# Second LayerNorm of batches 1 to 3 taken along the channels, its variances sent through DRAM for the power; weight parts requested by ScalarE

**Trace summary.** One profiled execution on the slowest core, in us unless ns is written; L12 is line 12 of the kernel. 1 busy time (PEld: TensorE's weight loads), 2 busy tenths in 40 slices (PEclk: granted clock), 3 DMA queues, 4 the chain that ended last, 5 costly groups with the idle time before them and its releaser, 6 DMA issues.

```text
span 1955.1 us, 20961 instructions
## 1 busy us (share of the span) xinstructions
PE 1855.7 (95%) x8960; PEld 880.2 (45%) x8960; DVE 801.0 (41%) x870; ACT 554.6 (28%) x651; POOL 278.4 (14%) x299
## 2 busy tenths in 40 slices
PE   1189999999999999999999999999999999999999
PEld 0144444445444444444444444444444444444444
DVE  7978779874505666511143575631210000000000
ACT  5069544524314434300002434410001221110000
POOL 4337311544310010100000110000000000000000
PEclk9999999999999999999999999999999999999999
DMA  7639666785443433433323342332232122213330
GB/s 246 238 131 326 240 240 236 266 300 169 159 151 140 145 130 141 172 111 100 129 95 121 140 172 104 133 130 94 101 129 93 59 86 86 97 62 122 129 119 32
DMA packets 76028, 287.14 MB, mean 147 GB/s; under 512 B 7200, under 2 KB 7200, under 8 KB 68768
## 3 DMA queue, kind: packets, MB, share of 16 engines
q1 hardware_dynamic: 75792, 285.77, 41.5%
q10 hardware_dynamic: 144, 0.05, 0.0%
HBM read 218.67 MB, written 67.11 MB: 146 GB/s over the span
## 4 chain that ended last, share of the span: by engine, by line
PE 92%; ACT 1%; DVE 1%; POOL 1%; issue 0%; DVEq 0%; POOLq 0%
PE accs L707 45%; PE accs L685 43%; PE front L657 1%; PE front L633 1%; PE back L666 1%; POOL W L364 0%; DVE xin L518 0%; ACT W L441 0%; DVE xh L543 0%; POOL rstd L344 0%; ACT DT L450 0%; DVE stats L497 0%; DVE xin L530 0%; ACT L450 0%; ACT L419 0%
## 5 line engine op out<-in xcount | busy, mean ns | idle before, releaser
L685 PE MATMUL accs<-XT,W 128*128 128x512 f16 x4096 | 895.7, 380 | 4.2 <-ACT XT L424 2.4
L707 PE MATMUL accs<-DT,W 128*128 128x512 f16 x4096 | 892.5, 379 | 0.0
L685 PEld LDWEIGHTS accs<-XT,W 128*128 128x128 f16 x4096 | 400.9, 98 | 478.2 <-issue 5.9
L707 PEld LDWEIGHTS accs<-DT,W 128*128 128x128 f16 x4096 | 400.1, 98 | 471.6
L450 ACT ACTIVATE DT<-accs,small 128x512 f16<-128x512 f32 x256 | 175.6, 686 | 526.9 <-PE accs L685 526.3
L578 DVE SCALAR_TENSOR_TENSOR xo<-e,tg,xo 128x512 f32<-128x512 f16 x64 | 50.1, 784 | 654.1 <-ACT e L458 654.1
L458 ACT ACTIVATE e<-accs,small 128x512 f16<-128x512 f32 x64 | 44.0, 687 | 625.2 <-PE accs L707 625.1
L567 DVE RECIPROCAL S<-front 128x512 f32<-128x512 f32 x64 | 214.3, 3349 | 0.0
L352 POOL TENSOR_TENSOR X<-X,S 128x512 f32<-128x512 f32 x64 | 78.1, 1220 | 626.9 <-DVE S L570 626.9
L553 DVE TENSOR_TENSOR front<-front,V 128x512 f32<-128x512 f32 x64 | 44.6, 697 | 233.4 <-ACT front L419 233.3
L497 DVE BATCH_NORM_STATS2 stats<-front 128x6 f32<-128x512 f32 x60 | 38.9, 689 | 203.9 <-PE front L657 203.9
(11 more groups left out here) (49 smaller groups left out, 570.3 us busy)
## 6 DMA issues: line engine op xcount, KB each, us to landing
W<-parts_dram SPq DMA_DIRECT2D x56, 2048.0 KB, 8.4
parts_dram<-W SPq DMA_DIRECT2D x64, 512.0 KB, 5.6
stage<-w_in SPq DMA_DIRECT2D x52, 512.0 KB, 5.8
xin<-x_in SPq DMA_DIRECT2D x32, 512.0 KB, 6.9
V<-vT_in SPq DMA_DIRECT2D x64, 256.0 KB, 4.2
X<-xT_in SPq DMA_DIRECT2D x64, 256.0 KB, 5.6
x_dram<-X SPq DMA_DIRECT2D x32, 512.0 KB, 4.7
xo<-x_dram SPq DMA_DIRECT2D x32, 512.0 KB, 4.0
```

Source lines behind the costliest of these rows:

```text
L685: mm = nc.tensor.matmul(acc[m % BANKS], W[:, (nb // Q) % 2, part, nb % Q, P * c:P * (c + 1)], XT[:, c, HALF * half:HALF * (half + 1)], sta ...
L707: mm = nc.tensor.matmul(acc[m % BANKS], W[:, s % 2, part, q, P * c:P * (c + 1)], DT[:, nb, HALF * half:HALF * (half + 1)], start=(nb == 0 ...
```

**Timings so far.**

- time, median of 3: 1955.81 us (1955.75 to 1955.96)
- time of the profiled execution: 1956.89 us
- its span: 1955.1 us
- TensorE matmuls busy (PE): 1855.7 us, 95%
- VectorE busy (DVE): 801.0 us, 41%
- ScalarE busy (ACT): 554.6 us, 28%
- GpSimd busy (POOL): 278.4 us, 14%
- granted TensorE clock: 1.00

**Task.**

```python
# x, ctx: (4, 1024, 1024) float32; W0: (4096, 1024), W1: (1024, 4096)
def _layernorm(x, axis=-1, eps=1e-05):
    m = jnp.mean(x, axis=axis, keepdims=True)
    v = jnp.var(x, axis=axis, keepdims=True)
    return (x - m) / jnp.sqrt(v + eps)

def _wkv(w, u, k, v):        # a recurrence over time, per channel
    def step(carry, kv_t):   # y = (A*p + E*v) / (A*q + E), p, q decay by exp(w)
        ...

def _ffn(x, W0, bias0, W1, bias1):
    X = x.astype(float16)
    D = gelu(X @ W0.T + bias0, approximate=False).astype(float16)
    return (D @ W1.T + bias1).astype(float16)

x = x + tanh(g_xattn) * _wkv(w, u, _layernorm(x), ctx)
x = x + tanh(g_ffn) * _ffn(_layernorm(x), W0, bias0, W1, bias1)
```

**Change tried.** For batches 1 to 3 the second LayerNorm no longer goes over tiles with tokens on the partitions. It works on halves of 512 tokens, with the channels on the partitions: GpSimd adds up the eight blocks of X2 as they are made (`total`), one fp32 matmul with a matrix of 1/1024 (`share`) puts the mean of each token on all partitions, VectorE subtracts it in place (8 x 128x512), ScalarE squares, VectorE adds up the squares, a second fp32 matmul gives the variance on all partitions. One row of it (512 numbers) goes to DRAM and comes back as 128x4, GpSimd takes the power there, the result goes to DRAM and comes back broadcast to 128x512, and VectorE multiplies it into XT (8 x 128x512). Batch 0 keeps its path. ScalarE requests the weight parts instead of SyncE, apart from the first and the one at the end of batch 0; loads of V are requested two slots later.

```diff
+    for h in range(2):
+        MEAN_SLOT[2 + h] = 98 + 13 * h
-        for i in range(TILES):
-            LN2_SLOT[T + i] = (at + 72 + 6 * i, at + 75 + 6 * i)
+        for h in range(2):
+            MEAN_SLOT[2 * (b + 1) + h] = at + 72 + 18 * h
...
+VAR_AFTER, DEV_AFTER, SCALE_AFTER = 6, 8, 11
+CENTRE_AT = {k + 1 + i: (half, i) for half, k in MEAN_SLOT.items() for i in range(CB // 2)}
+SCALE_AT = {k + SCALE_AFTER + i: (half, i) for half, k in MEAN_SLOT.items() for i in range(CB // 2)}
...
 # SyncE
-                    elif k % (2 * Q) == 0 and not (b == B - 1 and k == SLOTS - 2 * Q):
-                        load_parts(...)
+                    if K - 1 in VAR_AT:
+                        half = VAR_AT[K - 1]
+                        sp.wait_ge(dev_ready, half - 1)
+                        sp.dma_start(var_dram[half, 0:1], total[0:1, half % 2, :]).then_inc(var_stored, 16)
+                        sp.wait_ge(var_stored, 16 * (half - 1))
+                        sp.dma_start(tokens[:, 0, :], var_dram[half, 0].rearrange("(p k) -> p k", p=P))\
+                            .then_inc(var_landed, 16)
+                    if K - 1 in DEV_AT:
+                        half = DEV_AT[K - 1]
+                        sp.wait_ge(dev_done, half - 1)
+                        sp.dma_start(var_dram[half, 1].rearrange("(p k) -> p k", p=P), tokens[:, 1, :])\
+                            .then_inc(dev_stored, 16)
+                        sp.wait_ge(dev_stored, 16 * (half - 1))
+                        sp.dma_start(total[:, half % 2, :], var_dram[half, 1:2].to_broadcast([P, HALF]))\
+                            .then_inc(dev_landed, 16)
+                    for n in UNITS_AT.get(K - 2, ()):
+                        if n + 2 < UNITS * B:
+                            load_v(n + 2)
...
 # GpSimd, in residual(n)
+                if n >= UNITS and c:
+                    ...
+                    nc.gpsimd.tensor_tensor(total[:, half % 2, :], X2[:, n % UNITS - 1, :] if c == 1 else
+                                            total[:, half % 2, :], slot, ALU.add).then_inc(sum_done, 1)
+            def deviation(half):
+                ...
+                nc.gpsimd.tensor_tensor(tokens[:, 1, :], tokens[:, 0, :], power[:, :].to_broadcast([P, HT]), ALU.pow)\
+                    .then_inc(dev_done, 1)
 # ScalarE
+                nc.scalar.activation(front[1][:, c % 2, :], X2[:, CB * (half % 2) + c, :], ACT.Square)\
+                    .then_inc(squared, 1)
...
+                    if b and k % (2 * Q) == 0 and not (b == B - 1 and k == SLOTS - 2 * Q):
+                        load_parts(...)
 # VectorE
+            def centre(half, c):
+                ...
+                nc.vector.tensor_tensor(slot, slot, front[0][:, 0, :], ALU.subtract).then_inc(centred, 1)
+            def add_square(half, c):
+                ...
+                    nc.vector.tensor_tensor(squares, squares, front[1][:, c % 2, :], ALU.add).then_inc(added, 1)
+            def variance(half):
+                dve.wait_ge(var_done, half - 1)
+                nc.vector.tensor_scalar(total[:, half % 2, :], front[0][:, 1, :], EPS, None, ALU.add)\
+                    .then_inc(dev_ready, 1)
+            def scale(half, c):
+                ...
+                nc.vector.tensor_tensor(XT[:, c, HALF * h:HALF * (h + 1)], X2[:, CB * h + c, :],
+                                        total[:, h, :], ALU.mult).then_inc(scaled, 1)
 # TensorE
+            def means(half):
+                pe.wait_ge(sum_done, (CB - 1) * (half - 1))
+                pe.wait_ge(y_done, UNITS * (half // 2 + 1))
+                if half % 2:
+                    pe.wait_ge(dev_ready, half - 2)
+                nc.tensor.matmul(front[0][:, 0, :], share[:, :], total[:, half % 2, :], start=True, stop=True)\
+                    .then_inc(mean_done, 1)
+            def variances(half):
+                pe.wait_ge(added, CB * (half - 1))
+                nc.tensor.matmul(front[0][:, 1, :], share[:, :], squares, start=True, stop=True)\
+                    .then_inc(var_done, 1)
...
-                    if k == 0:
-                        pe.wait_ge(xt_copied, TILES * (b + 1) if b else HT)
+                    if k == 0 and b == 0:
+                        pe.wait_ge(xt_copied, HT)
+                    if k == 0 and b:
+                        pe.wait_ge(scaled, UNITS * b)
```

More of the change, by code:

```diff
@@ L35 @@
 LN2_SLOT = {}
+MEAN_SLOT = {}
+VAR_AFTER, DEV_AFTER, SCALE_AFTER = 6, 8, 11
 def place_front():
@@ L47, in place_front @@
         LN2_SLOT[HT + i] = (27 + i, 29 + i)
-    for i in range(TILES):
-        LN2_SLOT[TILES + i] = (88 + 2 * i, 90 + 2 * i)
+    for h in range(2):
+        MEAN_SLOT[2 + h] = 98 + 13 * h
     for i in range(HT):
@@ L68 @@
 X2_AT = {k[1]: T for T, k in LN2_SLOT.items()}
+MEAN_AT = {k: half for half, k in MEAN_SLOT.items()}
+VAR_AT = {k + VAR_AFTER: half for half, k in MEAN_SLOT.items()}
+DEV_AT = {k + DEV_AFTER: half for half, k in MEAN_SLOT.items()}
+CENTRE_AT = {k + 1 + i: (half, i) for half, k in MEAN_SLOT.items() for i in range(CB // 2)}
+SCALE_AT = {k + SCALE_AFTER + i: (half, i) for half, k in MEAN_SLOT.items() for i in range(CB // 2)}
 def group_of(b, k):
@@ L88, in build @@
     x2_view = x2_dram.rearrange("b (h c) p u t -> b c u p h t", h=2)
+    var_dram = nc.dram_tensor("var_dram", (2 * B, 2, HALF), F32).ap()
     parts_dram = nc.dram_tensor("parts_dram", (2 * STEPS, P, 2 * Q * 1024), F16).ap()
@@ L102, in sems @@
             return [sem(f"{name}{i}") for i in range(n)]
+        share = sb("share", [P, P])
         ident, ident16 = sb("ident", [P, P]), sb("ident16", [P, P], F16)
@@ L119, in build @@
         xh = sb("xh", [P, H], F16)
+        total = sb("total", [P, 2, HALF])
+        squares = xh[:, :].bitcast(F32)
+        tokens = sb("tokens", [P, 2, HT])
         V = sb("V", [P, 2, HALF])
@@ L150, in build @@
         x2t_done, xt_done, xt_copied = sem("x2t_done"), sem("xt_done"), sem("xt_copied")
+        sum_done, mean_done, centred, squared, added, var_done, dev_ready, dev_done, scaled = (
+            sem(n) for n in ("sum_done", "mean_done", "centred", "squared", "added", "var_done", "dev_ready",
+                             "dev_done", "scaled"))
+        var_stored, var_landed, dev_stored, dev_landed = (
+            sem(n) for n in ("var_stored", "var_landed", "dev_stored", "dev_landed"))
         hi_done, ws_done, lo_done = sem("hi_done"), sem("ws_done"), sem("lo_done")
@@ L168, in last_stage_of, with parts_to_w @@
             return GROUPS * (b + 1)
+        def parts_to_w(engine, s):
+            engine.dma_start(W[:, s % 2, :, :, :].rearrange("p a q n -> p (a q n)"), parts_dram[s])\
+                .then_inc(w_landed[s % 2], 16)
         @block.sync
@@ L187, in load_xT @@
                 if b:
-                    sp.wait_ge(x2t_done, TILES * (b - 1) + HT * (i // CB + 1))
+                    if b == 1:
+                        sp.wait_ge(x2t_done, HT * (i // CB + 1))
+                    else:
+                        sp.wait_ge(scaled, UNITS * (b - 2) + CB * (i // CB + 1))
                     sp.wait_ge(x2_stored[(b - 1) % 2], 16 * CB * ((b - 1) // 2 + 1))
@@ L212, in load_parts @@
                 sp.wait_ge(mm_done, groups)
-                sp.dma_start(W[:, s % 2, :, :, :].rearrange("p a q n -> p (a q n)"), parts_dram[s])\
-                    .then_inc(w_landed[s % 2], 16)
+                parts_to_w(sp, s)
             def load_xo(b, s):
@@ L265, in _ @@
                             sp.wait_ge(w_stored[1], 16 * NB // 2)
-                        if NB <= k < 2 * NB - Q and k % Q == 0:
-                            load_parts((k - NB) // Q + 1, k)
                         if k == NB + 2 * Q:
@@ L283, in _ @@
                             load_parts(0, group_of(0, k - 1) + 1)
-                    elif k % (2 * Q) == 0 and not (b == B - 1 and k == SLOTS - 2 * Q):
-                        load_parts((k // (2 * Q) + 1) % (2 * STEPS),
-                                   GROUPS * b if k == 0 else group_of(b, k - 1) + 1)
-                    for n in UNITS_AT.get(K, ()):
+                    if K - 1 in VAR_AT:
[14 more added lines that the diff above has]
+                    for n in UNITS_AT.get(K - 2, ()):
                         if n + 2 < UNITS * B:
                             load_v(n + 2)
+                    for n in UNITS_AT.get(K, ()):
                         if n % UNITS < UNITS - 4:
@@ L319, in _ @@
             nc.gpsimd.memset(power[:, :], -0.5).then_inc(s_pool0, 1)
+            nc.gpsimd.memset(share[:, :], 1.0 / H).then_inc(s_pool0, 1)
             nc.gpsimd.iota(negt[:, :], [[-P, TILES]], base=0, channel_multiplier=-1,
@@ L322, in _ @@
             nc.gpsimd.memset(seeds[:, :, :, :], SEED).then_inc(s_pool0, 1)
-            pool.wait_ge(s_pool0, 4)
+            pool.wait_ge(s_pool0, 5)
             nc.gpsimd.affine_select(out=ident[:, :], in_=ident[:, :], compare_op=ALU.not_equal, fill=1.0,
```

(96 more changed lines are left out.)

**Predicted.** The prediction took TensorE to bound the kernel where the change acts, so only its own instructions and new waits count. The sum was 1955.8 - 31.7 + 10.4 = 1934.5 us, given as 1935 us, range 1927 to 1944.

**Outcome.** The kernel now needs 0.98% less time.

| | before | after |
|---|---|---|
| time, median | 1955.88 us (1955.75 to 1956.78) | 1937.43 us (1934.34 to 1938.15) |
| ratio, 95% interval | | 0.9902 (0.9884 to 0.9919) |
| span of the execution that left the trace | 1955.1 us | 1932.5 us (its own time 1934.34 us) |

The traced execution is the quickest of the four; the other three took 1937.18, 1937.67 and 1938.15 us. That scatter of 3 to 4 us is itself part of what has to be explained.

A forecast was written before the change was run, and what follows sets the result against it.

The forecast's parts named there:

- The step that 31.7 us are removed: TensorE, 24 token tiles of batches 1 to 3: eight fp32 transposes (0.87 us) and eight fp16 (0.45 us) go, 31.7 us, all on the path.
- The step that twelve fp32 products cost 0.87 us each: TensorE, added fp32 matmuls of 512 columns: estimated at twice the fp32 transposes' rate, 10.4 us in all, 5.2 at the lower bound.
- The requests by ScalarE: Weight parts requested by ScalarE instead of SyncE: the prediction's sum held no term for this.
- The allowance of a few us for V: Loads of V asked for two slots later (4.2 us, under two slots): at most a few us lost in batch 0.
- The step that the chain of the last half is tightest: Batch 0, variance in slot 117 to use in slot 128: 25 to 35 us of work expected to fit in 38 us.
- at most a few us: Loss allowed if the last half's chain in batch 0 makes TensorE wait; expected to fit, nothing in the sum.
- The two large terms: TensorE's instructions: 31.7 us of transposes removed, 10.4 us of fp32 matmuls added.
- The strongest way to the other side: VectorE stands for late transfers; TensorE waits 10 us or more at three batch starts and in batch 0: 1965 us; slower 0.06.

**Why the prediction was right, and where it missed.**

**The cause of the gain.** The kernel went from 1955.88 to 1937.43 us because TensorE, which waits for nobody from 240 us on in either trace (the middle of batch 0's first product), has less to do between its matmuls. The 24 token tiles of batches 1 to 3 cost it 1.32 us each in transposes (0.87 in fp32, 0.45 in fp16), 31.7 us; the twelve fp32 products that took their place cost 0.85 us each, 10.2 us. The three stretches concerned got shorter by 7.17, 7.12 and 7.13 us, and all others stayed within 0.7 us. The traced executions differ by 1.2 us more than that, from the time TensorE spent at its lower clock level at the start: eight transposes took 1.03 us in one trace where they took 0.62 us in the other. With the transposes put back as instructions on a constant tile, whose results nobody reads, those stretches grew by 31.8 us in sum and the time went to 1967.86 us, against 1937.88 us for the change on the same chip. That is the main cause, and it was shown.

**The step that 31.7 us are removed.** Right, to 0.1 us in the traces.

**The step that twelve fp32 products cost 0.87 us each, by an estimate of twice the time per column of the fp32 transposes.** Right: 0.85 us. The trace shows each product as two matmuls of 0.43 us, and 0.85 us is also four times the 0.216 us of an fp16 matmul of 512 columns. The Trainium skill, "FP8 and Floating Point Precision", TensorE Precision Notes, says that true fp32 takes four passes through the array; the trace agrees for these products, with 0.85 against 4 x 0.216 = 0.86 us. The fp32 transposes took 0.109 us where the fp16 ones took 0.056 us, twice and not four times as long.

**The requests by ScalarE, to which the sum gave no term.** Right: with the requests alone moved, the kernel before took 1957.00 against 1957.07 us. The allowance of a few us for V, asked for two slots later, was not needed either.

**The step that the chain of the last half is tightest, with 25 to 35 us of 38.** The place was wrong, and the size came out right although its terms do not add up to it: four transfers at 4 to 9 us and eight multiplications of 0.7 us make 21.6 to 41.6 us. From the variance product of the last half in batch 0 (541.95 us) to the end of its scaling (570.71) passed 28.8 us, and TensorE used the result at 580.79: 10 us of room, and 9.8 to 10.4 us in the other traces with the new LayerNorm. The four transfers took 1.2, 1.6, 8.6 and 3.4 us; a term that the prediction did not have is the 6.2 us between the power on GpSimd (done at 547.56) and the request of its store (553.79), in which SyncE waited for TensorE to free the place of a weight part that it requests just ahead. The tight place is ahead of this chain, and the prediction did not look at it: the input of that same variance product (the second half of batch 1), in slot 117 of batch 0 (a slot is 16 matmuls, 3.45 us). The product waits for VectorE, and VectorE, which works in order, first waits for the broadcast of the first half's deviations and then has multiplications, the first LayerNorm's tiles, centring and squares to do, within about 20 us. In the two traces of the change that came out 0.3 and 1.4 us ahead.

**The 3 us that are lacking.** The prediction held "at most a few us" possible and put nothing into its sum. The count gives 1934.5 us; three of four executions took 1937.2 to 1938.2, and three of four again in a second series of the unaltered change. What was seen: with the same LayerNorm and the requests as before, a trace has TensorE waiting 1.88 us at that variance product, behind one multiplication of VectorE that lasted 2.6 us instead of 0.69 while GpSimd ran a subtraction on the same memory. In one trace of the change the two began within 0.01 us of each other and it was GpSimd that was held up (2.69 us instead of 2.13); in the other they did not meet. The stretch with the wait is 2.15 us longer than without it. The start, with its clock, differs by 1.4 us between the two traces of the change. An estimate from these: 1934.34 + 2.15 + 1.4 = 1937.9 us, which is where the longer executions lie.

What was not seen is the wait in a longer execution of the change itself, since both executions of it that left a trace were the quickest of their four. A short stretch at the lower clock level, which the mean granted clock of 0.999 in four of the six longer ones would allow, is not excluded either. With the first half begun six slots earlier, the gap is 2.6 us and the kernel took 1934.77 us (1934.20 to 1935.58), 21.5 us under the kernel before on the same chip: the full count, with only the scatter of the start. But beginning the first half two slots later, which should have made the wait worse, gave 1934.99 us (1934.56 to 1935.31) with a wait of 0.2 us in its trace: the broadcast landed only 1.2 us later and no multiplication was held up for long. Both kernels ran on a chip on which the change itself was not run, so the chip is not excluded as a reason for their steadiness. So the cause of the lacking 3 us stays open in part: a meeting of VectorE and GpSimd just behind the broadcast is the best supported, and how much room there is does not decide it alone.

**The number.** 1935 us stood against 1937.43 measured. The two large terms were right; the 2.4 us between lie in the scatter told above. The strongest way to the other side, 10 us of waits at each batch start, did not happen: TensorE has no wait at the start of batches 1 to 3.

**What to carry to other kernels.**

Where one engine is busy without a gap, price a change by that engine's start-to-start times in the old timeline and count every instruction that appears or goes; 65 us more of busy time on VectorE and GpSimd, which had room, cost at most the 3 us of one wait. Then go through the new waits of that engine one by one, in the order of each helper engine's queue, and look for the one with the least room: it need not be the last of the chain. A wait with 0.3 us of room in one trace can be a wait of 2 us in the next execution if a helper's instruction on its path can be held up by another engine; here the two kernels with a shifted slot number did not show it, whether they had more room or less. Where runs scatter by a few us, compare the starts of the traces too: 1.4 us of it came from there.

**What the runs showed of the hardware that was not expected.**

- VectorE's multiplication of two SBUF tiles (128x512) took 0.69 us as a rule and 2.6 us when a GpSimd subtraction (2.13 us alone) had begun just ahead of it; GpSimd took 2.69 us where it came second. VectorE's operation with one input in PSUM was not held up.
- A 2 KB store to DRAM and the wait for it took 1.9 us where the last large requests were 3.3 us old, and 5.9 us (4.5 us in the second trace of the change) where 1 MB of requests was just ahead of it; behind a weight part of 2 MB, in the same queue, it took 8.6 us (553.79 to 562.38 in the change's trace).
- At 108.3 us, after a wait of 3.1 us, the same eight fp16 transposes took 0.62 us in one trace of the change and 1.03 us in the other, the times of the two clock levels. On one chip the kernel before took 1956.1 to 1956.4 us where the mean granted clock was listed as 0.996, and 1957.1 to 1957.3 us where it was 1.000: the higher mean did not go with the shorter time. In the trace listed as 1.000 those transposes still took 1.03 us, so that the listed mean misses the slow time ahead of the first change of level.
